# New order tables, and one full-partition copy for the inverse's level-1 products

## What was changed

Every slot of the five order tables has a new value. The entries `weights@0` and `weights@1` of the SyncE table are gone; those two loads stand ahead of the table in both kernels. The copy of the level-1 product takes all 128 partitions in one instruction in place of two of 32 partitions; the other 64 partitions of these columns of yc then receive what the bank held, and u1 does not read them. Of the tables, the lines with most of the common entries are shown.

```diff
 PE_SLOTS = {
...
-    "nk": (98.5,), "kk": (102.5, 109), "v1": (123.5, 131.5), "qz": (141,), "kq": (162,),
-    "vt": (175, 180.5, 183, 198), "y0": (210.5, 216), "kt": (212, 239.5), "u0": (224.5, 233), "y1": (237.5, 244),
-    "u1": (244, 250.5), "z0": (251,), "zt": (264,), "t1": (290.5,), "g": (270.5, 291.5, 293, 295), "xo": (302,),
-    "gr": (299, 315, 324, 333.5, 343.5, 352.5, 368.5), "ks": (308, 318, 326.5, 338, 350.5, 364, 374.5),
...
+    "v0": (67.897, 69.3871), "nk": (97.0124,), "kk": (105.2914, 108.7709), "v1": (121.3796, 131.4683),
+    "qz": (140.3941,), "kq": (165.7664,), "vt": (176.61, 181.922, 182.6689, 191.0878), "y0": (208.5374, 215.3804),
+    "kt": (197.9754, 240.3469), "u0": (225.5587, 234.7358), "y1": (235.0288, 241.6837), "u1": (241.6605, 257.325),
+    "z0": (260.0834,), "zt": (266.2798,), "t1": (286.086,), "g": (275.0858, 288.4715, 289.6715, 291.3234),
+    "xo": (297.5633,), "gr": (298.3875, 309.0044, 322.8745, 331.8635, 341.6373, 356.7897, 367.1807),
+    "ks": (308.528, 315.448, 325.9912, 340.2996, 342.8299, 365.6876, 371.5761), "qs": (376.627,), "pu": (378.4233,),
...
 ACT_SLOTS = {
-    "exps": (-330,), "decay": (-113.5,), "round": (37,), "k": (53, 68.5), "v0": (70.5, 79.5), "k_silu": (94.5,),
-    "k_square": (99,), "kk": (111, 114.5, 115.5, 119.5), "v1": (123.5, 140), "qz": (144,), "q_silu": (155.5,),
-    "v0_silu": (169,), "q_square": (156.5,), "v1_silu": (170.5,), "vt": (185, 187, 188.5, 203.5),
-    "kt": (218.5, 223, 242, 247), "xf": (231.5, 256.5), "y1": (240.5, 248), "p": (252, 256.5), "z0": (257.5,),
...
+    "exps": (-339.9059,), "decay": (-195.2419,), "round": (37.4842,), "k": (54.3037, 69.01), "v0": (74.6748, 84.3785),
+    "k_silu": (92.9109,), "k_square": (96.737,), "kk": (105.7175, 106.0061, 110.0982, 115.5772),
+    "v1": (130.3828, 139.1464), "qz": (148.45,), "q_silu": (154.5449,), "v0_silu": (171.8009,),
+    "q_square": (158.4808,), "v1_silu": (174.8926,), "vt": (186.6348, 188.7744, 189.5302, 201.4148),
+    "kt": (205.3854, 207.0199, 240.835, 244.4004), "xf": (233.4579, 253.5093), "y1": (240.825, 253.589),
...
 POOL_SLOTS = {
-    "split": (198,), "triangle": (273.5, 281.5), "roots": (309,), "scale": (519.5,), "split@0": (-114,),
...
+    "split": (187.11,), "triangle": (252.7778, 253.774), "roots": (288.8955,), "scale": (507.7563,),
...
                 elif name == "y1":
                     b = filled(n, name, j)
-                    for p in (QB, HB + QB):
-                        last = A(yc[p:p + QB, group(j), 0:QB], units(b, 0, p, QB, QB), ACT.Copy, scale=-1.0)
-                    last.then_inc(y1_done.sem, 1)
+                    A(yc[:, group(j), 0:QB], units(b, 0, 0, C, QB), ACT.Copy, scale=-1.0).then_inc(y1_done.sem, 1)
```

More of the change, by code:

```diff
@@ L54 @@
 PE_SLOTS = {
-    "gate_rows": (-379.5,), "decays_turned": (-319,), "products_turned": (3,), "k": (47.5, 61), "v0": (69, 70.5),
[27 rows of a table removed]
+    "gate_rows": (-405.7458,), "decays_turned": (-301.2221,), "products_turned": (-51.9325,), "k": (48.2102, 57.0573),
[39 rows of a table added]
 }
 ACT_SLOTS = {
-    "exps": (-330,), "decay": (-113.5,), "round": (37,), "k": (53, 68.5), "v0": (70.5, 79.5), "k_silu": (94.5,),
[28 rows of a table removed]
+    "exps": (-339.9059,), "decay": (-195.2419,), "round": (37.4842,), "k": (54.3037, 69.01), "v0": (74.6748, 84.3785),
@@ L114 @@
+    "k_silu": (92.9109,), "k_square": (96.737,), "kk": (105.7175, 106.0061, 110.0982, 115.5772),
[36 rows of a table added]
 }
 DVE_SLOTS = {
[L116 to L119, removed]
[22 rows of a table removed]
+    "gates": (-686.6848,), "residual_gates": (-187.9567,), "softplus": (-292.0116, -243.0116, -190.0816),
@@ new lines @@
+    "beta": (-587.3457,), "products": (-173.3477,), "tables": (29.8805,), "k_conv": (68.2497, 68.2536, 68.6091),
+    "nk": (90.2753, 91.0098, 91.1249), "decays": (79.5317, 81.2667, 89.8995, 91.4145), "wl": (108.8863,),
+    "v0_conv": (97.671, 116.006, 119.4216), "v1_conv": (135.235, 137.9012, 164.3731),
+    "q_conv": (136.6679, 139.5852, 144.4942), "kq": (161.8785,), "substitute": (144.8527, 155.7409, 167.1632),
+    "turn": (188.9416, 190.0252), "u0": (217.9082, 225.3901), "turn_again": (218.0199, 225.831),
[32 rows of a table added]
@@ L142 @@
 }
 POOL_SLOTS = {
-    "split": (198,), "triangle": (273.5, 281.5), "roots": (309,), "scale": (519.5,), "split@0": (-114,),
[4 rows of a table removed]
+    "split": (187.11,), "triangle": (252.7778, 253.774), "roots": (288.8955,), "scale": (507.7563,),
+    "split@0": (-84.6478,), "triangle@0": (19.3046, 88.8618), "roots@0": (298.2322,), "scale@0": (517.9848,),
+    "split@15": (181.5672,), "triangle@15": (225.0036, 269.5488), "roots@15": (286.5108,), "scale@15": (481.6907,),
+    "split@1": (49.6776,), "split@14": (164.0144,), "triangle@1": (268.0398, 282.3134),
@@ L149 @@
+    "triangle@14": (210.2573, 247.0521), "roots@1": (315.6692,), "roots@14": (299.1777,), "scale@1": (526.9563,),
+    "scale@14": (544.0871,),
 }
 SP_SLOTS = {
-    "weights": (-3.5,), "decays": (39.5,), "gather": (102,), "blocks_in": (108.5,), "out_weights": (196.5,),
[7 rows of a table removed]
+    "weights": (24.2295,), "decays": (44.3091,), "gather": (137.6902,), "blocks_in": (138.1438,),
+    "out_weights": (298.2326,), "blocks_out": (182.5555,), "scatter": (186.0643,), "decays@0": (-221.7124,),
+    "gather@0": (-162.7206,), "blocks_in@0": (-136.8131,), "out_weights@0": (4.13,), "blocks_out@0": (155.8627,),
@@ new lines @@
+    "scatter@0": (157.9806,), "weights@15": (-3.4142,), "decays@15": (101.4156,), "gather@15": (119.2737,),
+    "blocks_in@15": (122.5863,), "out_weights@15": (303.508,), "blocks_out@15": (269.6903,),
+    "scatter@15": (462.3086,), "weights@14": (22.2628,), "decays@1": (45.0731,), "decays@14": (38.5094,),
+    "gather@1": (129.092,), "gather@14": (121.548,), "blocks_in@1": (142.4079,), "blocks_in@14": (191.1286,),
+    "out_weights@1": (145.0148,), "out_weights@14": (553.3396,), "blocks_out@1": (184.2812,),
@@ L159 @@
+    "blocks_out@14": (209.211,), "scatter@1": (223.5476,), "scatter@14": (210.9111,),
 }
```

## What the kernel has to compute

```python
q, k, v = jnp.split(_silu(conv(hidden_states @ W_qkvz)), [KDIM, 2 * KDIM], axis=-1)
q = _l2norm(jnp.repeat(q, 2, axis=2)) * DK ** (-0.5)
k = _l2norm(jnp.repeat(k, 2, axis=2))
def step(S, inp):
    q_t, k_t, v_t, a_t, b_t = inp
    S = S * a_t[..., None, None]
    err = jnp.einsum('bhkv,bhk->bhv', S, k_t)
    v_new = (v_t - err) * b_t[..., None]
    S = S + k_t[..., None] * v_new[..., None, :]
    return S, jnp.einsum('bhkv,bhk->bhv', S, q_t)
_, o = jax.lax.scan(step, S0, (tm(q), tm(k), tm(v), tm(alpha), tm(beta)))
og = o * _silu(z)
og = og * jax.lax.rsqrt(jnp.mean(og * og, axis=-1, keepdims=True) + EPS) * norm_weight
x = x + ga * (og.reshape(Bv, Tv, VDIM) @ W_out)
```

## Baseline

| what | us |
|---|---|
| median of 3 runs | 795.45 |
| lowest, highest | 789.03, 796.18 |
| span of the profiled execution, slowest core | 791.2 |
| spans of the 8 cores in it | 775.2 to 791.2 |
| TensorE matmul busy | 716.5 (91%) |
| VectorE busy | 636.1 (80%) |
| ScalarE busy | 615.1 (78%) |
| GpSimd busy | 197.3 (25%) |

### Profiler output for the unedited kernel

One profiled execution on the slowest core, in us unless ns is written; L12 is line 12 of the kernel. 1 busy time (PEld: TensorE's weight loads), 2 busy tenths in 40 slices (PEclk: granted clock), 3 DMA queues, 4 the chain that ended last, 5 costly groups with the idle time before them and its releaser, 6 DMA issues.

```text
span 791.2 us, 28940 instructions; the slowest of 8 cores (775.2 to 791.2 us)
## 1 busy us (share of the span) xinstructions
PE 716.5 (91%) x12092; PEld 620.9 (78%) x12092; DVE 636.1 (80%) x1669; ACT 615.1 (78%) x1563; POOL 197.3 (25%) x136
## 2 busy tenths in 40 slices
PE   8655899999999999999999999999999998899797
PEld 7644668887888788888888878888888888788587
DVE  4888777988898988898989888888888877753545
ACT  0453888998999899999999979898989888574131
POOL 1004222232332233232323232424141413010100
PEclk9785789999999999999999999999999989886989
DMA  6121322232313040404040403132313120101920
GB/s 183 50 68 20 116 68 57 54 84 52 100 29 110 16 122 17 122 16 122 17 122 17 121 17 101 38 97 47 100 33 106 24 74 9 47 7 44 271 93 7
DMA packets 112082, 55.34 MB, mean 70 GB/s; under 512 B 81712, under 2 KB 105648, under 8 KB 109904
## 3 DMA queue, kind: packets, MB, share of 16 engines
q1 hardware_dynamic: 111952, 53.50, 25.3%
HBM read 49.01 MB, written 4.46 MB: 68 GB/s over the span
## 4 chain that ended last, share of the span: by engine, by line
PE 51%; ACT 20%; DVE 18%; issue 8%; DMA 1%; SPq 1%; POOL 0%; DVEq 0%; ACTq 0%
PE bank L610 11%; PE bank L805 6%; PE bank L620 6%; PE bank L798 6%; DVE cacc L1260 5%; DVE lt L1173 4%; PE bank L774 3%; PE bank L763 3%; ACT xf L1033 2%; ACT xf L1013 2%; PE bank L865 2%; PE bank L690 2%; PE bank L835 2%; ACT xpad L939 2%; ACT km L1005 2%
## 5 line engine op out<-in xcount | busy, mean ns | idle before, releaser
L1298 DVE SCALAR_TENSOR_TENSOR cacc<-xpad,cw,cacc 128x1024 f32<-128x1024 f32 x96 | 127.3, 1326 | 0.2
L1487 POOL TENSOR_TENSOR am<-am,lt 128x1024 f32<-128x1024 f32 x32 | 82.2, 2573 | 120.9 <-DVE lt L1173 87.2
L1363 DVE SCALAR_TENSOR_TENSOR rr<-bank,tab,vp 128x128 f32<-128x128 f32 x224 | 68.4, 344 | 33.4 <-PE bank L805 31.9
L610 PE MATMUL bank<-h_hi,w_hi 128*128 128x512 f32 x192 | 73.7, 468 | 14.6 <-POOL w_lo L1479 10.3
L939 ACT ACTIVATE xpad<-bank 128x512 f32<-128x512 f32 x96 | 58.9, 613 | 29.8 <-PE bank L610 29.1
L960 ACT ACTIVATE am<-bank,sj 128x128 f32<-128x128 f32 x256 | 71.4, 420 | 13.5 <-DVE sj L1280 9.7
L805 PE MATMUL bank<-st,kT 128*128 128x128 f32 x448 | 79.7, 301 | 2.1 <-DVE st L1377 1.9
L798 PE MATMUL bank<-rr,gk 128*128 128x128 f32 x384 | 70.3, 308 | 9.6 <-DVE rr L1363 9.5
L1173 DVE TENSOR_TENSOR_SCAN lt<-lt,cst 128x512 f32<-128x512 f32 x64 | 74.7, 1206 | 0.2 <-DMA lt<-decays 0.2
L798 PEld LDWEIGHTS bank<-rr,gk 128*128 128x128 f32 x384 | 57.0, 201 | 21.0 <-DVE rr L1363 14.9
L1377 DVE SCALAR_TENSOR_TENSOR st<-st,tab,bank 128x128 f32<-128x128 f32 x192 | 58.7, 343 | 17.9 <-PE bank L798 16.5
(11 more groups left out here) (223 smaller groups left out, 1711.9 us busy)
## 6 DMA issues: line engine op xcount, KB each, us to landing
lt<-decays SPq DMA_DIRECT2D x16, 1024.0 KB, 5.1
wq<-in_L_attn_W_qkvz SPq DMA_DIRECT2D x16, 768.0 KB, 5.0
wo<-in_L_attn_W_out SPq DMA_DIRECT2D x16, 256.0 KB, 2.9
diagonal_blocks<-am SPq DMA_DIRECT2D x128, 16.0 KB, 1.7
nt<-diagonal_blocks SPq DMA_DIRECT2D x16, 128.0 KB, 2.0
block_inverses<-xg SPq DMA_DIRECT2D x16, 128.0 KB, 1.7
xd<-block_inverses SPq DMA_DIRECT2D x128, 16.0 KB, 2.1
am<-in_L_ffn_we SPq DMA_DIRECT2D x2, 1024.0 KB, 9.4
```

The lines of the kernel that those rows point to most:

```text
L610: last = PE.matmul(b[:, :], w[:, k, col - KCOL:col - KCOL + 128], h[:, k, 512 * q:512 * (q + 1)], start=(i == 0), stop=(i == len(parts) - 1))
L1298: V.scalar_tensor_tensor(out=cacc[1 + h][:, :], in0=xpad[1 + h][:, j:j + T], scalar=taps[:, 2 + h, j:j + 1], in1=cacc[1 + h][:, :], op0=AL ...
L1487: P.tensor_tensor(own, own, decay, ALU.mult).then_inc(am_ready.sem, 1)
```

## Forecast, written ahead of the run

TensorE was taken to set the pace in the middle, idle only about 1.8 us a pass. From 795.45 us, 3 us for the merged copy and 4 us for the order gave about 788.5 us, range 776 to 799 us.

## On the chip

New time over old: 0.970, so faster.

The kernel after takes 772.11 us (median of 4 runs) where the kernel before, run beside it, takes 794.71 us. The ratio is 0.970, with a 95% interval of 0.964 to 0.976, so the change makes it 3.0% faster. One of the four runs, 819.35 us, fell in the slow state, with the cores of one die at a lower clock; it counts in the median and not in the ratio.

The account below looks back on a forecast made before the run.

Parts of the forecast that it names:

- TensorE's idle time of 1.8 us a pass: Middle, 200 to 600 us: TensorE idles 17.9 us in all, roughly 1.8 us a pass, so the order can give little.
- the order at 4 us: Whole kernel: the new order tables keep the work and move it, for a gain of 4 us.
- the entries of the common passes change places only with their neighbours: Order tables, middle passes: common entries change order only between neighbours, so the middle can give little.
- The first passes hold more: From 60 to 110 us TensorE is busy 36.6 of 50 us and waits 10.3 us for split weights; more to gain.
- the sum: Whole kernel: 795.45 us less 3 us for the merged copy and 4 us for the order, about 788.5 us.
- The merged copy: ScalarE, 32 halves: 11 to 12 us less work in all, of which 3 us was taken as gain.
- The strongest way to the other side: Key transposes hold a PSUM bank, a later fill waits 0.8 us longer in 16 passes: 808 us; slower by over 1%: 0.11.

Follow-up runs that it names:

- three swaps: Kernel before with the first and fifth r ahead of convolution taps, fifth key-state product ahead of a projection, query squares right behind SiLU: 791.77 us, ratio 0.999.

## Review

### Why the prediction was wrong

The forecast was 788.5 us, with 776 to 799 us; the kernel took 772.11 us. The direction was right, and the gain was more than three times as large as forecast.

**The main cause of the result is the new order, by the waits between the engines that it shortens.** With the new tables alone, and the level-1 products copied as before, the kernel took 771.8 us, ratio 0.975 (0.968 to 0.982). Between the profiles of before and after, passes 4 to 11 take 13.9 us less (310.0 against 323.9 us) and passes 12 to 15 10.5 us less (128.1 against 138.6 us), while the end of pass 3 comes 5.4 us later. That the order does it is shown; which waits carry the gain is shown in part, as told below.

**The step that failed** was to take TensorE's idle time of 1.8 us a pass as the bound of what a new order can give in the middle, and so to put the order at 4 us; alone it gave 20.7 us. The idle time hardly moved. Over passes 4 to 11, as the median of the eight cores, it was 1.7 us a pass before and 1.5 us after, while the busy time fell from 38.7 to 37.2 us with the same matmuls. So busy time was not a fixed amount of work. Matmul records overlap: before, they add up to 161 us in a pass of about 40 us, so a short stop is hidden under the ends of the matmuls ahead of it. The starts of the matmuls tell more. Taking each line's usual distance between starts, the same in both kernels, TensorE stopped for 9.7 us a pass beyond it before and for 7.7 us after (an estimate, whose level hangs on what is taken as usual). The Trainium skill, "Trainium Kernel Development and Optimization", section "Performance Expectations", says that matmul busy time is a poor measure of how near a kernel is to its limit, since matmuls are pipelined. By that rule this case's trace agrees: from 200 to 600 us the matmul row barely moved (382.1 and 381.7 of 400 us), and the share of weight loads rose from 83% to 85% (331.9 to 340.3 of 400 us).

Another premise, that the entries of the common passes change places only with their neighbours, does not hold for all of them: the second of two transposes of the inverse's blocks moves ahead of seven other parts of VectorE's list, and it matters: with the two transposes moved up alone, a pass of the old order took 0.6 us less.

What paces the middle of the kernel before is a chain of waits through the in-order queues of VectorE, TensorE and ScalarE. Three kernels in the old order left out work on it or off it. The numbers are medians of the passes 4 to 11 in which TensorE had the full clock (2.4 GHz) all through, 40.03 us before. With about 1.0 us a pass of VectorE work left out that lay off the chain, they stayed at 40.03 us. With the merged copy, which takes one instruction of 0.38 us off the chain, they took 39.78 us. With eight projection matmuls on it left out, about 1.8 us, they took 39.45 us, but 38 of 64 passes then had a stretch at the low clock and took 41.0 us, so that nothing was gained. No engine's work sets the pass alone.

The new order shortens such waits: from 200 to 600 us VectorE waited 16.4 us for the products of the keys with the state before, and 7.2 us after. Four moves on one round of the chain (the first and the fifth r, which VectorE forms from these products in each step of the recurrence, earlier on VectorE with the fifth key-state product earlier on TensorE, the query squares earlier on ScalarE, the two transposes into VectorE's wait for the key norms) cut a pass at full clock from 40.03 to 39.18 us, of the 38.77 us that the whole order reaches. Over passes 4 to 11 they gave 5.8 of the 13.9 us, and the kernel with them was only 0.5% faster (0.995, with 0.991 to 0.999). Which moves bring the rest is open. About 2 of the 13.9 us between before and after belong to a single long pass of the kernel before (pass 8, 41.9 us), whose cause is open too.

**"The first passes hold more"** had the wrong sign. The first passes were to hold most of the 4 us, since TensorE waits there; their end comes 5.4 us later. TensorE's wait for the split weights grew from 10.3 to 12.9 us and the one for the key squares from 12.7 to 15.6 us, and from 60 to 110 us its clock was 0.64 to 0.76 on the eight cores, where it had been 0.69 to 0.86. The prediction took visible idle time for time that the change would recover, without following where the tables for these passes put the work. How the 5.4 us divide among these was not tested.

**The last passes were not in the sum**, and gave 10.5 us. The new order of passes 11 to 15 in an otherwise old kernel also took 128.5 us for the last four, so this part seems to need nothing of the new order ahead; that kernel as a whole took 811.87 us, as the passes where the two orders meet took 50 us each, so it shows no gain in the total. TensorE's clock is part of the picture. Before, from 680 to 720 us, on the slowest core (0.71 to 0.92 over the eight cores):

```profile
680.00:700.00 20.00, 17.74 (x264) 16.95 (x258) 12.37 (x50) 11.93 (x27) 2.16 (x2) 0.74 0.09 15
700.00:720.00 20.00, 18.45 (x443) 16.51 (x441) 9.14 (x27) 13.97 (x41) 1.19 (x3) 0.72 0.02 4
```

and after, from 660 to 700 us (0.96 to 1.00 over the eight cores). Each row has the stretch, its length, the busy time of TensorE, weight loads, VectorE, ScalarE and GpSimd, then the clock:

```profile
660.00:680.00 20.00, 17.97 (x304) 15.40 (x302) 18.29 (x61) 14.48 (x33) 1.74 (x2) 1.00 0.14 31
680.00:700.00 20.00, 18.50 (x472) 16.26 (x473) 11.51 (x39) 15.32 (x45) 1.62 (x4) 1.00 0.13 27
```

The clock of 0.72 to 0.74 is a mix of 2.4 and 1.2 GHz, and 1.00 is 2.4 GHz all through. How the 10.5 us divide between the clock and the order itself was not separated.

**The merged copy** was taken at 3 us. In the forecast one instruction of 388 to 418 ns takes the place of two of 377 ns, and TensorE hardly waits for it. It takes 385 ns. Alone it made the kernel 0.5% faster (0.995, with 0.991 to 0.999, about 4 us), so the term was about right in the old order, and it came from a shorter pass, as above; in the new one no gain is measurable, 771.8 us with two copies and 772.1 us with one.

**The strongest way to the other side** was that the key transposes, issued ahead of the first products of the inverse, would hold a PSUM bank while ScalarE scales them, for 0.8 us in each pass and 808 us in all. It did not happen: TensorE's wait for the scaled keys is 0.6 us, once, in the whole span.

### What to carry to other kernels

Where several engines are 80 to 95% busy in a software pipeline, follow the chain of waits that repeats once a pass and list what work lies on it. Work left out off that chain gave nothing here (40.03 us a pass with and without it); work left out on it gave part of its length. Judge moves together, since a single one can merely move the wait: at full clock three swaps gave nothing, the moved transposes 0.61 us, and both together 0.85 us. Compare passes at the same clock: over all passes, the kernel with fewer matmuls seemed to gain nothing, and its passes at full clock were 0.6 us shorter. Look at the first and last passes by themselves, as they can give back or double what the middle gains. TensorE's busy share is no bound on what a new order can gain, since its busy time a pass fell from 38.7 to 37.2 us with the same matmuls.

### What the runs showed of the hardware

Less work can lower TensorE's clock: with eight projection matmuls a pass left out, the granted clock fell from 1.00 to 0.93 and 0.97 in two stretches of 100 us in the middle. In all, 38 of 64 passes had a stretch at 1.2 GHz, against 7 before, and took 41.0 us where the others took 39.45 us. The Trainium skill, "TensorE: Matmul & The Clock Gate", section "HAM oscillation — how this bites in real kernels", describes how gaps in TensorE's work bring the clock down again; by that rule this trace agrees, since TensorE's busy time in the stretch from 200 to 300 us fell from 94.6 to 90.8 us.

For ScalarE's copies from PSUM the number of partitions costs next to nothing: the copy of 32x256 elements took 377 ns, and that of 128x256 elements 385 ns.
